# Per-channel histogram and attention gate: one loop for the middle quads, a shorter setup, and one bit field moved to ScalarE in the first stage

## Chip, cores and metric
The kernel runs on one core of one Trainium2 chip. The metric is the device time of one execution in microseconds. Three runs of the kernel before gave 3484.55, 3485.88 and 3487.24 us; the median is 3485.88 us. About 0.2% (7 us) is what a measurement of this kernel can tell from no change.

## What is computed
The input x has 16 images of 64 channels of 256 x 256 pixels, float32. The reference, cut to what matters:

```python
flat = x.reshape(B * C, H * W)
in_range = (flat >= 0.0) & (flat <= 255.0)
idx = clip((flat * (256 / 255.0)).astype(int32), 0, 255)
dominant = histogram(idx, weights=in_range).argmax()     # fullest bin of each (image, channel)
att = (floor(x) != dominant)                             # 0 or 1 for each pixel
a = relu(bn1(conv1_w @ att + conv1_b))                   # 64 -> 64 channels, 1x1
a = sigmoid(bn2(conv2_w @ a + conv2_b))                  # 64 -> 1 channel
return x * a
```

So every image is read twice: once for the histograms of its 64 channels, and again, when the fullest bins are known, for the gate. bn1 and bn2 are folded into weights and biases in a setup.

## The kernel before
**Items.** The histogram pass cuts an image into 16 items of 4 channels each, laid out as 128 partitions x 2048 elements. The second pass cuts it into 16 items of 4096 pixels of all 64 channels, also 128 x 2048. The second pass of image n runs beside the histogram pass of image n+1: the lags `L_LOAD1 = 0` to `L_TOTALS = 6` (histogram) and `L_LOAD2 = 20` to `L_OUT = 23` (gate) are counted in steps of one item. So in steps 0 to 20 there is only histogram work, in the middle both, and in the last 16 or so only gate work.

**Histogram item.** SyncE loads the item. ScalarE makes `quanta` (L314, the bin number scaled to 16 bits) and a mask of the values in range (`high`, L325). VectorE takes the low bits out of `quanta` (L462, to `low`), shifts `quanta` right by 11 in place to get the field of the high bits (L464), and shifts the mask by that field (L475, to `high`). ScalarE turns `low` into a power of two (L342). In the next step VectorE spreads `high` over 8 slots and `low` over 4 (L390, 12 operations a step) as one-hot codes of 8-bit floats, and TensorE counts pairs with 256 matmuls (L517). ScalarE empties the counts (`raw`, L304), and small operations sum them. ScalarE makes the next `quanta` only after the previous item's L475, since `quanta` is one buffer.

**Decision.** Once an image the VectorE finds the fullest bins in ten small operations (L439 to L456) and writes `edge`. It stands in step 1 of the quad with `oc.image` set.

**Gate item.** ScalarE makes `att` from x and `edge` (L296), VectorE compares it (L413), TensorE convolves (L556), ScalarE applies relu (L286), TensorE does the second convolution (L571), ScalarE the sigmoid (L278), VectorE multiplies x by the gate (L408) and SyncE stores.

**The order.** Each engine has its own program, written out by hand in `body`, which gives the four steps of a "quad"; semaphores tie the engines together. `quads` calls `body` for SyncE, ScalarE and VectorE. Quads that differ are written out; equal ones are in a loop of the hardware (`Fori`). For images 2 to 15 there is an outer loop (L74, 14 passes) that holds two written-out quads, the second with the decision, and an inner loop (L77) of two passes for the other two. TensorE has its own loops (`pairs`), which the change leaves alone. In the built program VectorE's inner loop is 115 instructions long and its outer loop 354, the inner one among them.

**Setup.** SyncE issues seven loads of constants and only then the first x. VectorE waits for all seven, then runs 19 small operations, each of which waits for the one before (`link`). Between them GpSimd raises two arrays to the power -0.5: `norm`, 2 columns (L260), and `rows`, 64 columns (L261). ScalarE waits for the end of the setup before its first item, and TensorE does too.

Of the kernel before, what the change touches and what calls it, by code (L numbers as in the profile page):

```python
# [4 lines left out]
C = 64  # L5
PIX = 256 * 256
P = 128
# [40 lines left out]
class Quad:  # L48


    def __init__(self, o, rep, image=None):
        self.o, self.rep, self.image = o, rep, image
# [11 lines left out]
def quads(eng, images, body):  # L64
# [53 lines left out]
def build(nc, x, w1t, w2r, par, keys_in, sel_in, gather_in, rows_in, out, bin_scale):  # L118
# [8 lines left out]
    with ctx:  # L127
# [34 lines left out]
        half = sb("half", [P, C], fp32)  # L162
        rows = sb("rows", [P, 2, C], fp32)
# [30 lines left out]
        SETUP = 19  # L194
# [18 lines left out]
        def _(sp):  # L213
            for dst, src in ((w_rest, w1t), (w2, w2r), (params, par)):
                sp.dma_start(dst[:, :], src).then_inc(consts_in, 16)
            sp.dma_start(rows[:, :, :].rearrange("p n k -> p (n k)"), rows_in).then_inc(consts_in, 16)
            sp.dma_start(keys[:, :, :].rearrange("p r k -> p (r k)"), keys_in).then_inc(consts_in, 16)
            sp.dma_start(sel[:, :, :].rearrange("p u k -> p (u k)"), sel_in).then_inc(consts_in, 16)
            sp.dma_start(gather32[:, 0:SLOTS * TROWS], gather_in).then_inc(consts_in, 16)

# [36 lines left out]
        @block.gpsimd  # L257
        def _(pool):
            pool.wait_ge(setup_dve, 4)
            nc.gpsimd.tensor_tensor(norm[:, 2:4], norm[:, 0:2], norm[:, 6:8], ALU.pow).then_inc(setup_pool, 1)  # L260
            nc.gpsimd.tensor_tensor(rows[:, 1, :], rows[:, 1, :], half[:, :], ALU.pow).then_inc(setup_pool, 1)  # L261

        @block.scalar
        def _(act):
            A = nc.scalar

            def body(oc):
                for j in range(STEPS):
                    hist, late, prep = oc.exists(j, L_HIST, n1), oc.exists(j, L_LATE, n1), oc.exists(j, L_PREP, n1)
                    conv, last = oc.exists(j, L_CONV, n1), oc.exists(j, L_OUT, n1)  # L270
                    busy = prep or hist

# [16 lines left out]
                    def halves():  # L289
                        e, k = oc.count(j, L_HALVES), buf2(j, L_HALVES)  # L290
                        act.wait_ge(x2_in[k], (oc.o + ((j - L_HALVES - k) // STEPS + 1)) * 32)
                        if oc.image is not None and j == L_HALVES % STEPS:
                            act.wait_ge(s_edge, oc.image * (P // R))
# [51 lines left out]
            act.wait_ge(setup_dve, SETUP)  # L345
# [3 lines left out]
        def _(dve):  # L349
# [9 lines left out]
            dve.wait_ge(consts_in, 16 * 7)  # L359
            link(V.tensor_scalar(norm[:, 0:2], both[:, 4, :], BN_EPS, None, ALU.add))  # L360
            link(V.memset(norm[:, 6:8], -0.5))
            link(V.memset(half[:, :], -0.5))
            link(V.tensor_scalar(rows[:, 1, :], rows[:, 1, :], BN_EPS, None, ALU.add))
            dve.wait_ge(setup_pool, 2)
            link(V.tensor_tensor(rows[:, 0, :], rows[:, 0, :], rows[:, 1, :], ALU.mult))
            link(V.tensor_tensor(w_rest[:, :], w_rest[:, :], rows[:, 0, :], ALU.mult))
            link(V.tensor_tensor(norm[:, 4:6], both[:, 1, :], norm[:, 2:4], ALU.mult))
            link(V.tensor_tensor(norm[:, 2:4], both[:, 3, :], norm[:, 4:6], ALU.mult))
# [23 lines left out]
            def body(oc):  # L392
                o = oc.o
                for j in range(STEPS):
# [3 lines left out]
                    busy = prep or hist  # L398
                    if hot:
# [10 lines left out]
                    def attention():  # L410
                        e, a = oc.count(j, L_HALVES), att[(j - L_HALVES) % 2]
                        dve.wait_ge(s_halves, e + 1)
                        V.tensor_scalar(a[:, :], a[:, :].bitcast(u16), 1.0, None, ALU.is_gt).then_inc(s_att, 1)  # L413

# [21 lines left out]
                    if decide and j == 1:  # L436
                        dve.wait_ge(s_sums, oc.image * DUETS)
                        for a, unit in ((0, 64.0), (1, 256.0 * 1024.0)):
                            V.scalar_tensor_tensor(  # L439
# [204 lines left out]
```

## Time and profile before

| what | value |
|---|---|
| median of 3 runs | 3485.88 us |
| the profiled execution's own time | 3485.17 us |
| its span in the trace | 3483.3 us |
| VectorE (DVE) busy | 3305.9 us, 95% |
| ScalarE (ACT) busy | 3229.8 us, 93% |
| TensorE (PE) matmuls busy | 3085.5 us, 89% |
| 16 DMA engines busy, q1 | 80.5% |
| TensorE clock granted, mean | 0.979 of full speed |

Busy time is the time in which an engine works on an instruction; register, branch, semaphore and DMA-issuing instructions are not in it. The time of an execution is 1.9 us longer than its span. DVE is VectorE, ACT is ScalarE, PE is TensorE, PEld its weight loads, POOL is GpSimd, SP is SyncE; a q behind an engine's name means its sequencer, which reads the program and hands work to the engine.

### The profile page before, as it was taken

To read this page: it belongs to the slowest core of one execution; us is meant where nothing else is said; L and a number is where in the kernel's file an instruction comes from. 1 tells how busy PE (TensorE), PEld (TensorE's weight loads), DVE (VectorE), ACT (ScalarE), POOL (GpSimd) and SP (SyncE) were. 2 spreads that over 40 slices of the span, in tenths; PEclk is the share of its full clock that TensorE was granted. 3 is DMA by queue.
4 is the path that set the end of the run, shared out by engine and by line. 5 is a ranking of instruction groups with operands and counts; after the bars stand their busy time and mean duration, and the time that the engine had idled before them with its cause. 6 is when DMAs were issued, how large, how long until landed. Compare 5 with 4: busy or idle time off the path is not lost.

```text
span 3483.3 us, 185878 instructions
## 1 busy us (share of the span) xinstructions
PE 3085.5 (89%) x80896; PEld 2408.3 (69%) x80896; DVE 3305.9 (95%) x5171; ACT 3229.8 (93%) x2818; POOL 11.4 (0%) x6
## 2 busy tenths in 40 slices
PE   4889899998999999899999999999899999999965
PEld 4867777776777777677777777777677777777731
DVE  7989999999999999999999999999999999999943
ACT  5679999999999999999999999999999999999976
POOL 1000000000000000000000000000000000000000
PEclk9999999999999999999999999999999999999987
DMA  3368888888888888888888888888888888888888
GB/s 117 109 170 232 241 240 247 239 245 235 248 247 232 249 231 250 238 239 242 241 246 235 249 245 232 250 233 249 239 244 244 236 246 229 252 244 234 223 223 228
DMA packets 259228, 807.59 MB, mean 232 GB/s; under 512 B 29296, under 2 KB 29552, under 8 KB 226288
## 3 DMA queue, kind: packets, MB, share of 16 engines
q1 hardware_dynamic: 259056, 805.98, 80.5%
q14 instruction: 148, 1.21, 0.1%
q8 instruction: 24, 0.39, 0.0%
HBM read 537.43 MB, written 268.44 MB: 231 GB/s over the span
## 4 chain that ended last, share of the span: by engine, by line
DVE 68%; issue 19%; PE 7%; DMA 3%; ACT 1%; SPq 1%; DVEq 1%; POOL 0%; ACTq 0%; POOLq 0%
DVE onehot_h L390 26%; DVE onehot_l L390 14%; DVE x L408 11%; DVE low L462 4%; DVE quanta L464 4%; DVE high L475 4%; PE counts L517 4%; DMA out_y<-x 2%; DVE att L413 2%; PE pre L556 1%; PE logit L571 1%; DVE parts L492 1%; ACT gate L278 1%; DVE sums L434 0%; SPq L237 0%
## 5 line engine op out<-in xcount | busy, mean ns | idle before, releaser
L517 PEld LDWEIGHTS counts<-onehot_l,onehot_h 128*128 128x128 fp8e5 x65536 | 1952.9, 98 | 226.9 <-issue 220.3
L517 PE MATMUL counts<-onehot_l,onehot_h 128*128 128x64 fp8e5 x65536 | 2013.6, 193 | 56.9 <-DVE onehot_l L390 45.9
L390 DVE TENSOR_SCALAR onehot_h<-high 128x2048 uint16<-128x2048 uint16 x2048 | 1288.4, 677 | 23.1 <-issue 16.8
L556 PE MATMUL pre<-att,w_part 64*64 64x512 bf16 x6144 | 454.7, 399 | 318.0 <-DVE att L413 266.9
L408 DVE TENSOR_TENSOR x<-x,gate 128x1024 f32<-128x1024 f32 x512 | 619.2, 1209 | 89.2 <-ACT gate L278 89.2
L390 DVE TENSOR_SCALAR onehot_l<-low 128x2048 uint16<-128x2048 uint16 x1024 | 653.5, 677 | 0.0
L286 ACT ACTIVATE hidden<-pre,norm 128x1024 f32<-128x1024 f32 x512 | 581.9, 1136 | 64.9 <-PE pre L556 63.8
L278 ACT ACTIVATE gate<-logit,norm 128x1024 f32<-128x1024 f32 x512 | 581.9, 1137 | 17.7 <-PE logit L571 16.4
L571 PE MATMUL logit<-hidden,w 64*64 64x512 f32 x4096 | 565.4, 621 | 3.9 <-issue 2.4
L296 ACT ACTIVATE att<-x,edge 128x2048 int16<-128x2048 f32 x256 | 516.4, 2017 | 21.1 <-DMA x<-in_x 17.9
L314 ACT ACTIVATE quanta<-x 128x2048 int16<-128x2048 f32 x256 | 496.3, 1938 | 11.9 <-DVE edge L379 10.1
L325 ACT ACTIVATE high<-x 128x2048 uint16<-128x2048 f32 x256 | 499.2, 1950 | 0.4 <-DVE onehot_l L390 0.4
L342 ACT ACTIVATE low<-low 128x2048 uint16<-128x2048 bf16 x256 | 494.0, 1930 | 0.0
L556 PEld LDWEIGHTS pre<-att,w_part 64*64 64x64 bf16 x6144 | 155.3, 108 | 437.5 <-issue 382.7
L304 ACT ACTIVATE raw<-counts 128x512 f32<-128x512 f32 x512 | 317.5, 620 | 120.2 <-PE counts L517 104.2
L475 DVE TENSOR_TENSOR high<-high,quanta 128x2048 uint16<-128x2048 uint16 x256 | 309.2, 1208 | 0.4 <-ACT high L325 0.4
L529 PEld LDWEIGHTS diag<-raw,sel 128*32 128x32 f32 x4096 | 99.8, 108 | 195.7 <-ACT raw L304 98.3
L571 PEld LDWEIGHTS logit<-hidden,w 64*64 64x64 f32 x4096 | 163.5, 138 | 96.4 <-issue 27.1
L413 DVE TENSOR_SCALAR att<-att 128x2048 bf16<-128x2048 uint16 x256 | 173.5, 678 | 31.6 <-ACT att L296 31.6
L462 DVE TENSOR_SCALAR low<-quanta 128x2048 uint16<-128x2048 uint16 x256 | 173.0, 676 | 2.5 <-ACT quanta L314 2.0
L464 DVE TENSOR_SCALAR quanta<-quanta 128x2048 uint16<-128x2048 uint16 x256 | 173.2, 677 | 0.0
L529 PE MATMUL diag<-raw,sel 128*32 128x128 f32 x4096 | 171.4, 282 | 0.3 <-issue 0.3
(35 smaller groups left out, 332.7 us busy)
## 6 DMA issues: line engine op xcount, KB each, us to landing
x<-in_x SPq DMA_DIRECT2D x256, 1024.0 KB, 5.5
x<-in_x SPq DMA_DIRECT2D x512, 512.0 KB, 6.4
out_y<-x SPq DMA_DIRECT2D x1024, 256.0 KB, 3.9
keys<-in_keys SPq DMA_DIRECT2D x1, 256.0 KB, 2.8
sel<-in_sel SPq DMA_DIRECT2D x1, 128.0 KB, 2.6
rows<-in_rows SPq DMA_DIRECT2D x1, 64.0 KB, 2.1
w_rest<-in_w1t SPq DMA_DIRECT2D x1, 32.0 KB, 1.9
w<-in_w SPq DMA_DIRECT2D x1, 32.0 KB, 1.9
```

What stands on the lines that cost most here:

```text
L278: A.activation(gate[s][:, :], logit[:, :], ACT.Sigmoid, bias=norm[:, 1:2]).then_inc(s_gate, 1)
L286: A.activation(hidden[s][:, :], pre[:, :], ACT.Relu, bias=norm[:, 0:1]).then_inc(s_hidden, 1)
L296: A.activation(att[(j - L_HALVES) % 2][:, :].bitcast(i16), x2[k][:, :], ACT.Identity, scale=2.0, bias=edge[:, 0:1]).then_inc(s_halves, 1)
L314: A.activation(quanta[:, :], src, ACT.Copy, scale=128.0 * bin_scale, bias=-0.5)\
L325: A.activation(high[b][:, :], src, ACT.Sign, scale=-1.0, bias=255.0 + 2.0 ** -16)\
L342: A.activation(low[b][:, :], low[b][:, :].bitcast(bf16), ACT.Copy, scale=2.0 ** 111)\
L390: return V.tensor_scalar(dst, src.rearrange("p (t u) -> p t u", u=U), abs(by), mask, op, ALU.bitwise_and)
L408: V.tensor_tensor(cols, cols, gate[s][:, :], ALU.mult).then_inc(s_product, 1)
L475: V.tensor_tensor(high[bp][:, :], high[bp][:, :], quanta[:, :].bitcast(u16), ALU.logical_shift_left).then_inc(s_high, 1)
L517: last = T.matmul(counts[h][:, WN * g:WN * (g + 1)], oh[:, WM * at:WM * (at + 1)], ol[:, WN * at:WN * (at + 1)], start=t % PACK == 0, stop ...
L556: last = T.matmul(pre[C * k:C * (k + 1), 512 * side:512 * (side + 1)], w_part[n][rows, :], att[b][rows, SUB * s + 512 * k:SUB * s + 512 * ...
L571: last = T.matmul(logit[C * side:C * (side + 1), 512 * k:512 * (k + 1)], w2[rows, :], hidden[s][rows, 512 * side:512 * (side + 1)], start= ...
```

## The change
There are three parts. First, the outer loop with its two written-out quads and its inner loop becomes one loop over all 56 middle quads with one body; the decision stands in it behind a condition on VectorE (`q % 4 == 1`), and ScalarE's wait for `edge` is made in every quad, with the number of the image worked out from q. Second, the setup: six loads of constants are issued from ScalarE's queue and the seventh (`rows`) is gone; SyncE begins with x; ScalarE waits for the setup only before its first gate item; GpSimd makes the 2-column power alone; VectorE makes the per-column factor from it by an addition, a 32 x 32 transpose and eight copies of 32 x 32, so the setup has 27 linked operations. Third, in the steps before the first gate item (`early`, 19 items), ScalarE makes the field of the high bits, right behind its mask, and VectorE's L464 is left out there.

```diff
     if images > 2:
-        with eng.Fori(2, images) as n:
-            body(Quad(n * QUADS, 2 * QUADS))
-            body(Quad(n * QUADS + 1, 2 * QUADS + 1, n))
-            with eng.Fori(2, QUADS) as q:
-                body(Quad(n * QUADS + q, 2 * QUADS + 2))
+        with eng.Fori(2 * QUADS, total) as q:
+            body(Quad(q, 2 * QUADS, (q - 1) // QUADS, (q - QUADS - 1) // QUADS, q % QUADS == 1))
...
-            pool.wait_ge(setup_dve, 4)
+            pool.wait_ge(setup_dve, 2)
             nc.gpsimd.tensor_tensor(norm[:, 2:4], norm[:, 0:2], norm[:, 6:8], ALU.pow).then_inc(setup_pool, 1)
-            nc.gpsimd.tensor_tensor(rows[:, 1, :], rows[:, 1, :], half[:, :], ALU.pow).then_inc(setup_pool, 1)
...
+            for dst, src in ((w_rest, w1t), (w2, w2r), (params, par)):
+                act.dma_start(dst[:, :], src).then_inc(consts_in, 16)
+            act.dma_start(keys[:, :, :].rearrange("p r k -> p (r k)"), keys_in).then_inc(consts_in, 16)
+            act.dma_start(sel[:, :, :].rearrange("p u k -> p (u k)"), sel_in).then_inc(consts_in, 16)
+            act.dma_start(gather32[:, 0:SLOTS * TROWS], gather_in).then_inc(consts_in, 16)
...
+                        if early:
+                            act.wait_ge(s_lowbits, ip + 1)
+                            A.activation(quanta[:, :], quanta[:, :], ACT.Copy, scale=2.0 ** -11,
+                                         bias=2.0 ** -12 - 0.5).then_inc(s_field, 1)
...
-            act.wait_ge(setup_dve, SETUP)
             quads(act, images, body)
...
+            link(V.memset(spread[:, 0, :], 0.0))
+            dve.wait_ge(setup_pool, 1)
             link(V.tensor_tensor(norm[:, 4:6], both[:, 1, :], norm[:, 2:4], ALU.mult))
+            link(V.tensor_scalar(spread[:, 0, :], spread[:, 0, :], norm[:, 4:5], None, ALU.add))
+            link(V.transpose(spread[:, 1, :], spread[:, 0, :]))
+            for q in range(P // R):
+                for n in range(2):
+                    link(V.tensor_copy(rows[R * q:R * (q + 1), R * n:R * (n + 1)], spread[R * n:R * (n + 1), 1, :]))
+            link(V.tensor_tensor(w_rest[:, :], w_rest[:, :], rows[:, :], ALU.mult))
...
                     if decide and j == 1:
+                        if oc.within is None:
+                            decision()
+                        else:
+                            with dve.If(oc.within):
+                                decision()
...
+                        if not early:
+                            V.tensor_scalar(quanta[:, :].bitcast(u16), quanta[:, :].bitcast(u16), 11, None,
+                                            ALU.logical_shift_right).then_inc(s_field, 1)
```

VectorE, the end of the outer loop over the images before, where the inner loop's jump stands right ahead of the outer one's:

```order
L413 TENSOR_SCALAR att<-att 128x2048 [waits halves_ready]
L390 TENSOR_SCALAR onehot_l<-low 128x256x8 x2
L492 SCALAR_TENSOR_TENSOR parts<-diag,parts 128x128 [waits big_ready]
L77 REGISTER_ALU
L77 COMPARE_AND_BRANCH
L74 REGISTER_ALU
L74 COMPARE_AND_BRANCH
```

The same engine now, in step 1 of the one body, where the decision stands behind its condition (the lines between are the decision's own operations):

```order
L463 COPY sums<-totals 32x64
L469 REGISTER_ALU
L469 COMPARE_AND_BRANCH
L422 ISA
L424 SCALAR_TENSOR_TENSOR sums<-sums,keys 32x256 [waits sums_ready]
L424 SCALAR_TENSOR_TENSOR sums<-sums,keys 32x256
L427 REGISTER_ALU
L428 TENSOR_REDUCE best<-sums 32x32 [waits key_ready]
```

The whole loop of VectorE, from L76's first to its last instruction, is 131 instructions long in the built program, and ends in one jump.

ScalarE, one histogram step of the first stage before (`high` is the mask, `low` the last operation of an item):

```order
L314 ACTIVATE quanta<-x_1 128x2048 [waits high_ready,x1_in1]
L325 ACTIVATE high<-x_1 128x2048 [waits onehots_ready]
L304 ACTIVATE raw<-counts 128x512 [waits diagonal_done,hist_done]
L339 ACTIVATE parts<-diag 128x128 [waits totals_done,diagonal_done]
L342 ACTIVATE low<-low 128x2048 [waits low_bits_ready]
```

And now:

```order
L313 ACTIVATE quanta<-x_1 128x2048 [waits high_ready,x1_in1]
L324 ACTIVATE high<-x_1 128x2048 [waits onehots_ready]
L328 ACTIVATE quanta<-quanta 128x2048 [waits low_bits_ready]
L303 ACTIVATE raw<-counts 128x512 [waits diagonal_done,hist_done]
L342 ACTIVATE parts<-diag 128x128 [waits totals_done,diagonal_done]
L345 ACTIVATE low<-low 128x2048 [waits low_bits_ready]
```

The new operation on `quanta` waits for VectorE's low bits, and the emptying of the counts, the `parts` and `low` of that step stand behind it.

## Rows read from the trace of the kernel before

**Rows 1.** The page, part 1: busy time, share of the span, instructions.
```profile
PE 3085.5 (89%) x80896; PEld 2408.3 (69%) x80896; DVE 3305.9 (95%) x5171; ACT 3229.8 (93%) x2818; POOL 11.4 (0%) x6
```
**Rows 2.** Windows by stage: us; busy PE, PEld, DVE, ACT, POOL; clock, DMA share, GB/s.
```profile
0.00:24.20 24.20, 0.00 (x0) 0.00 (x0) 3.33 (x19) 3.29 (x3) 11.43 (x6) 1.00 0.36 110
24.20:216.70 192.50, 155.10 (x4944) 148.34 (x4944) 190.10 (x321) 134.97 (x114) 0.00 (x0) 0.99 0.39 126
216.70:300.00 83.30, 70.57 (x1744) 53.88 (x1744) 70.94 (x111) 68.84 (x61) 0.00 (x0) 0.94 0.66 186
300.00:3300.00 3000.00, 2739.22 (x72808) 2156.64 (x72802) 2964.67 (x4631) 2894.37 (x2536) 0.00 (x0) 0.99 0.84 241
3300.00:3484.00 184.00, 120.58 (x1414) 49.42 (x1410) 76.87 (x93) 128.34 (x109) 0.00 (x0) 0.80 0.82 223
```
**Rows 3.** Waits of DVE from 300 to 3300 us: total us, times, longest.
```profile
DVE onehot_h L390 <- issue: 16.8, 13, 1.4
DVE x L408 <- ACT gate L278: 12.5, 16, 1.6
```
**Rows 4.** Timeline of DVE at the outer loop's jump: start, us, operation, idle before.
```profile
564.43 0.29 DVE L492 SCALAR_TENSOR_TENSOR parts<-diag,parts 128x128 f16<-128x128 f32 x1
566.15 1.29 DVE L390 TENSOR_SCALAR onehot_h<-high 128x2048 uint16<-128x2048 uint16 x2 [1.43 <-issue]
```
**Rows 5.** Timeline of DVE at the inner loop's jump.
```profile
513.62 0.28 DVE L492 SCALAR_TENSOR_TENSOR parts<-diag,parts 128x128 f16<-128x128 f32 x1
513.82 2.48 DVE L390 TENSOR_SCALAR onehot_h<-high 128x2048 uint16<-128x2048 uint16 x4
```
**Rows 6.** Line L77, the inner loop: DVE's sequencer, ns min/median/max, first and last.
```profile
L77 DVEq COMPARE_BRANCH  x28: 50/56/63, 511.0 to 3274.5; - x28
```
**Rows 7.** Timeline of all engines in the setup, 0 to 26 us.
```profile
3.56 0.43 SPq L219 DMA_DIRECT2D x<-in_gather  x1
...
6.72 0.17 DVE L360 TENSOR_SCALAR norm<-params 128x2 f32<-128x2 f32 x1 [6.72 <-DMA x<-in_gather]
...
7.51 0.70 POOL L260 TENSOR_TENSOR norm<-norm 128x2 f32<-128x2 f32 x1 [7.07 <-DVE rows L363]
8.19 10.55 POOL L261 TENSOR_TENSOR rows<-rows,half 128x64 f32<-128x64 f32 x1
10.82 1.28 ACT L314 ACT_TABLE_LOAD   x1 [10.82 <-DMA x<-in_x]
18.85 0.23 DVE L365 TENSOR_TENSOR rows<-rows 128x64 f32<-128x64 f32 x1 [11.41 <-POOL rows L261]
...
22.19 1.91 ACT L314 ACTIVATE quanta<-x 128x2048 int16<-128x2048 f32 x1 [10.08 <-DVE edge L379]
...
24.20 0.69 DVE L462 TENSOR_SCALAR low<-quanta 128x2048 uint16<-128x2048 uint16 x1 [2.05 <-ACT quanta L314]
```
**Rows 8.** Windows: nine tenths of the steady part of the first stage.
```profile
100.00:190.00 90.00, 77.91 (x2533) 74.33 (x2533) 90.00 (x153) 63.08 (x55) 0.00 (x0) 1.00 0.30 106
```
**Rows 9.** Timeline of one step of the first stage, 136 to 147 us.
```profile
135.97 1.90 ACT L314 ACTIVATE quanta<-x 128x2048 int16<-128x2048 f32 x1
...
136.53 2.48 DVE L390 TENSOR_SCALAR onehot_h<-high 128x2048 uint16<-128x2048 uint16 x4
...
137.77 1.90 ACT L325 ACTIVATE high<-x 128x2048 uint16<-128x2048 f32 x1
138.94 0.68 DVE L462 TENSOR_SCALAR low<-quanta 128x2048 uint16<-128x2048 uint16 x1
139.54 0.67 DVE L464 TENSOR_SCALAR quanta<-quanta 128x2048 uint16<-128x2048 uint16 x1
140.14 2.48 DVE L390 TENSOR_SCALAR onehot_h<-high 128x2048 uint16<-128x2048 uint16 x4
...
146.29 2.48 DVE L390 TENSOR_SCALAR onehot_h<-high 128x2048 uint16<-128x2048 uint16 x4
```
**Rows 10.** Waits of DVE from 24 to 216 us.
```profile
DVE onehot_h L390 <- PE counts L517: 1.6, 2, 0.9
```

More of the change, by code:

```diff
@@ L48, with __init__ @@
 class Quad:
-    def __init__(self, o, rep, image=None):
-        self.o, self.rep, self.image = o, rep, image
+    def __init__(self, o, rep, image=None, before=None, within=None):
+        self.o, self.rep, self.image, self.within = o, rep, image, within
+        self.before = image - 1 if before is None and image is not None else before
     def count(self, step, lag):
@@ L115, in pairs, with build @@
     body(Pair(end + many + 3, end + many + 3))
-def build(nc, x, w1t, w2r, par, keys_in, sel_in, gather_in, rows_in, out, bin_scale):
+def build(nc, x, w1t, w2r, par, keys_in, sel_in, gather_in, out, bin_scale):
     fp32, bf16, fp16 = mybir.dt.float32, mybir.dt.bfloat16, mybir.dt.float16
@@ L161, in build @@
         w_rest = sb("w_rest", [P, C], fp32)
-        half = sb("half", [P, C], fp32)
-        rows = sb("rows", [P, 2, C], fp32)
+        spread = sb("spread", [P, 2, R], fp32)
+        rows = sb("rows", [P, C], fp32)
         w_part = [sb(f"w_part{i}", [P, C], bf16) for i in range(3)]
@@ L193, in build @@
         block = ctx.enter_context(nc.Block())
-        SETUP = 19
+        SETUP = 27
         BIG, SMALL = 0, 1
@@ L213, in _ @@
         def _(sp):
[L214 to L219, printed above, removed]
             def store(oc, j, lag, s):
@@ L271, in body @@
                     busy = prep or hist
+                    early = not oc.at_least(j, L_HALVES, 0)
                     def sigmoid(s, lag):
@@ L291, in halves @@
                         act.wait_ge(x2_in[k], (oc.o + ((j - L_HALVES - k) // STEPS + 1)) * 32)
+                        if not oc.at_least(j, L_HALVES, 1):
+                            act.wait_ge(setup_dve, SETUP)
                         if oc.image is not None and j == L_HALVES % STEPS:
@@ L398, in body @@
                     busy = prep or hist
+                    early = not oc.at_least(j, L_HALVES, 0)
                     if hot:
@@ L413, in attention, with decision @@
                         V.tensor_scalar(a[:, :], a[:, :].bitcast(u16), 1.0, None, ALU.is_gt).then_inc(s_att, 1)
+                    def decision():
+                        dve.wait_ge(s_sums, oc.image * DUETS)
+                        for a, unit in ((0, 64.0), (1, 256.0 * 1024.0)):
+                            V.scalar_tensor_tensor(
+                                out=by_part(sums, a), in0=by_part(sums, a), scalar=unit, in1=by_part(keys, a),
+                                op0=ALU.mult, op1=ALU.add).then_inc(s_key, 1)
+                        dve.wait_ge(s_key, oc.image * 2)
+                        V.tensor_reduce(best[0:TROWS, :], sums[0:TROWS, :, :], axis=AX.X, op=ALU.max).then_inc(s_best, 1)
+                        dve.wait_ge(s_best, oc.image)
+                        V.transpose(turned[:, :], best[:, :]).then_inc(s_turned, 1)
+                        dve.wait_ge(s_turned, oc.image)
+                        V.tensor_reduce(kmax[:, :], turned[:, :].rearrange("r (s m) -> r s m", s=SLOTS),
+                                        axis=AX.X, op=ALU.max).then_inc(s_kmax, 1)
+                        dve.wait_ge(s_kmax, oc.image)
+                        V.tensor_scalar(kbin[:, :], kmax[:, :], 255, 255, ALU.bitwise_and, ALU.bitwise_xor)\
+                            .then_inc(s_kbin, 1)
+                        dve.wait_ge(s_kbin, oc.image)
+                        if oc.rep > QUADS + 1:
+                            dve.wait_ge(s_halves, oc.before * ITEMS)
+                        for q in range(P // R):
+                            V.tensor_scalar(edge[R * q:R * (q + 1), :], kbin[:, q % 2:q % 2 + 1], -2.0, -0.5,
+                                            ALU.mult, ALU.add).then_inc(s_edge, 1)
                     def high_words(first, end):
```

33 lines of the change are left out of this document (2 added, 31 removed).

## The prediction

> **What bounds the kernel now.** I read the page's busy times first [rows 1]: VectorE works 95% of the span, ScalarE 93%, TensorE 89%. An average over stages with different limits says little, so the windows by stage come next [rows 2]. Before 24.2 us nothing useful runs but two ScalarE operations: this is the setup. From 24.2 to 216.7 us, histograms alone, VectorE works 190.1 of 192.5 us and ScalarE only 135.0: VectorE is the bound and ScalarE has room. From 300 to 3300 us VectorE works 2964.7 of 3000 us and ScalarE 2894.4: VectorE is still the bound, with some 106 us of room on ScalarE. In the last 184 us VectorE works 76.9 us and the chain of the gate items sets the pace; the change doesn't touch it. So a microsecond taken off VectorE before 3300 us should come off the end.
>
> What is VectorE's idle time in the middle? The waits [rows 3] name two causes: 16.8 us in 13 stalls ended by "issue", that is, no semaphore was late, and 12.5 us waiting for the gate. The timeline puts such a stall at the outer loop's jump back [rows 4]: the last operation of a pass ends at 564.72, the first of the next starts at 566.15 after 1.43 us idle. At the inner loop's jump back [rows 5] the next operation starts at 513.82, 0.20 us after the start of the 0.28 us one before it: no idle at all, though the sequencer takes its jumps there too, 28 of them in about 56 ns each [rows 6]. So a jump back over 115 instructions is free and one over 354 costs 1.29 us on average; the 14 passes have 13 such jumps.
>
> **The change part by part.**
>
> *One loop.* It removes the 13 long jumps: 16.8 us of VectorE's time, all in a stage where VectorE is the bound. It makes 55 jumps back over 131 instructions. The nearest row is the inner loop's, 115 instructions, which is free [rows 5]; the other end is the outer one's, 1.29 us each. I take nothing, since 131 is much nearer to 115; the other end is a rival below. New on VectorE are a register operation and a conditional jump in each quad, 56 times, and a second jump behind the decision, 14 times. They are the sequencer's, at about 56 ns [rows 6], and stand behind queued one-hot operations of 0.60 us each; where the decision's last short operations leave little queued, some 0.1 us can show. Between nothing and 56 x 0.06 = 3.4 us I take 1.0 us. ScalarE's wait for `edge` in quads without a decision asks for a value already reached: nothing. Sum 15.8 us.
>
> *The setup.* Before, VectorE starts at 6.72, 3.2 us after the last load is issued [rows 7]. GpSimd's 2-column power takes 0.70 us, its 64-column one 10.55 us, and VectorE waits for it until 18.85. From there 15 linked operations run to 22.19, 0.22 us each. ScalarE then makes `quanta` and VectorE's first large operation starts at 24.20. Now the long power is gone. Two linked operations (0.4 us), the short power (0.7) and 0.1 for the handover come first, then 24 linked operations at 0.22 us, 5.3 us: 6.5 us from the constants' landing. ScalarE no longer waits for the setup, so the mask and `quanta` lie beside it: x landed at 10.82 before, behind all constants, and 1.9 us of `quanta` would end at 12.7 at the latest.
>
> When do the constants land? The last is now issued half a microsecond earlier, so at the best 6.2; at the worst they share the way with x until both are in, 10.8, where x alone ended before [rows 7]. I take 7.5, near the lower end since all constants are half a megabyte and each load of x is 1 MB. VectorE's first large operation then starts at 7.5 + 6.5 = 14.0: 10.2 us earlier, between 6.9 and 11.5. The Trainium skill speaks against this edit ("DMA: Bandwidth & Descriptors", Issuing engines are not separate DMA queues): DMAs started by ScalarE and by SyncE run on the same 16 engines and interleave. Taken at its hardest, constants last, this gives the 10.8, a sum smaller by 3.3 us and a time of about 3456; the rows before can't show it, since all loads were issued by SyncE.
>
> *The field on ScalarE.* L464 goes from 19 items. In a steady step it takes VectorE from 139.54 to 140.14, 0.60 us [rows 9]. In its place ScalarE runs one more operation of about 1.90 us, as L314 and L325. Does ScalarE have the room? In 90 us of the steady part it works 63.08 us, TensorE 77.91 and VectorE all 90 [rows 8]; for the step of 9.76 us of [rows 9] that is 6.8 us, with the new one 8.7, against a step of 9.16. TensorE needs 8.4. So both just fit.
>
> And in order? A step begins at 136.53. The low bits end 3.09 us into it, the mask 3.14 us, so the field would run from 3.1 to 5.0. VectorE's shift now comes after four one-hot operations from 139.54, that is at 5.4. The field is in time by 0.4 us. But a step shorter by 0.6 us leaves TensorE's counts, which ScalarE empties ahead of `quanta`, up to 0.6 us later in the next step, so between nothing and 0.2 us of wait may show in each step. The first two items have no work to hide it: the shift waits for 1.9 us on ScalarE where L464 took 0.6, up to 1.3 us, and I take a loss of 1.0 over both. The other 17 items give 17 x 0.60 = 10.2. VectorE waited for TensorE's counts twice [rows 10] and would wait 0.6 us more each time: 1.2 less. Of the possible 17 x 0.2 = 3.4 us I take 0.5. Sum 8.5 - 1.0 = 7.5 us, between 3.3 and 10.
>
> *The sum.* 15.8 + 10.2 + 7.5 = 33.5 us. Against the profiled execution's 3485.17 that gives 3451.7. The median of the runs is 3485.88, 0.7 above it, so I predict 3452 us, 1.0% less. What a measurement of this kernel can tell from no change is about 0.2%, 7 us.
>
> **The rivals.**
>
> *The one body is too long for a free jump (slower).* The trace shows 115 free and 354 not; the limit lies between. If it lies below 131, or if this loop lies badly, all 55 jumps back cost 1.29 us: 71 us, where 16.8 were. With the other 17.7 us kept and the 1.0 for the condition, the time is 3485.9 - 17.7 - 16.8 + 1.0 + 71 = 3523. For it: 131 is more than any length that the rows show as free. Against: it is 14% more, the condition's jump goes forward over 14 instructions only, and ScalarE's and SyncE's loops get no longer than theirs were. It decides from 0.6 us a jump on; below that the kernel is no slower. The Trainium skill ("Runtime: NRT & Kernel Launch", Instruction fetch mechanics) says that a taken jump whose target isn't in the window of two pages must wait for a fetch, and that prefetch is only sequential; a page is 256 instructions there. By it a loop of 131 fits, but one that crosses a page's end could lose its first page to the prefetch, which is this rival, with its 3523 us. Chance 6%.
>
> *ScalarE or TensorE binds in the first stage.* 8.7 and 8.4 us of 9.16 leave little, and the operations stand in a fixed order. If the step stays near 9.7 us, the part gives nothing or costs its 1.0: about 3461. The overlap within the step speaks against it. Chance 8%.
>
> *The stalls only hid another wait.* If the 16.8 us come back as a wait for the gate, which is there already with 12.5 us [rows 3], the loop gives nothing: about 3468. Against it: ScalarE is busy 96.5% of the middle against VectorE's 98.8% [rows 2], and its work would still fit after the cut of 0.6%. Chance 5%.
>
> *The clock's dips fall elsewhere.* TensorE's granted clock is 0.99 in the middle and VectorE waits for the gate about once an image, 16 times. With images of another length these waits may thin out or double: 12.5 us either way, 3440 to 3465. As a change of more than 8 us I give it 5%.
>
> **How the numbers follow.** The forecast has 76%, with a range of its own of 3444 to 3460 from the bounds of the setup (+3.3, -1.3), of the field (+4.2, -2.5) and of the condition (+2.4, -1.0), not all at once. The whole range is 3442 to 3465: it takes in ScalarE binding and most of the clock's share, and leaves out the long jumps, most of the hidden wait and the tails, under 2 in 10. Faster by over 0.2% (below 3478.9) are all cases but the first rival and an unknown one: 91%. Within 0.2%, where only part of the jumps stall: 3%. Slower: 6%.
>
> **What would show it.** In the new profile: VectorE's first large operation at 14 us; its row of waits for "issue" gone or below 2 us; steps of about 9.2 us before the first gate item, with VectorE busy almost all of it and a 1.9 us operation on `quanta` by ScalarE; the last 184 us as before; the time of an image in the middle shorter by 1.3 us. A stall at each jump back, a step above 9.6 us, constants that land after 9 us, or a gate wait that has grown by more than 8 us would show the step that failed. A time above 3470 us would make the prediction wrong in its largest term.

## The result, and the profile after

Six runs of the changed kernel gave a median of 3465.47 us (3463.52 to 3469.67), six of the kernel before beside them 3485.22 us (3482.26 to 3488.07): a ratio of 0.9944, with a 95% interval of 0.9931 to 0.9956. The forecast was 3452 us with a range up to 3465: the sign was right, the gain of 19.8 us was three fifths of the 33.5 us in the sum, and the time is 0.5 us above the range. The profiled execution took 3465.19 us, with a span of 3463.4 us.

The page's first part and its rows for the largest constant and for the one that lands last (`in_gather`), after (behind each: KB, and median us from issue to landing); the first part for before stands ahead of the prediction:
```profile
PE 3091.9 (89%) x80896; PEld 2418.0 (70%) x80896; DVE 3295.3 (95%) x5160; ACT 3260.4 (94%) x2837; POOL 0.9 (0%) x5
...
keys<-in_keys ACTq DMA_DIRECT2D x1, 256.0 KB, 7.2
...
x<-in_gather ACTq DMA_DIRECT2D x1, 32.0 KB, 6.9
```
ScalarE has 30.6 us more work than before and VectorE 10.6 us less [rows 1]. The windows by stage (us; busy PE, PEld, DVE, ACT, POOL; clock, DMA share, GB/s), to set against [rows 2]:
```profile
0.00:17.07 17.07, 0.00 (x0) 0.00 (x0) 4.71 (x27) 4.99 (x3) 0.90 (x5) 1.00 0.61 213
17.07:204.00 186.93, 155.90 (x4944) 148.99 (x4944) 178.53 (x300) 163.84 (x132) 0.00 (x0) 0.99 0.38 122
204.00:290.00 86.00, 72.16 (x1787) 54.98 (x1788) 73.66 (x115) 71.56 (x62) 0.00 (x0) 0.94 0.68 186
290.00:3280.00 2990.00, 2745.62 (x72725) 2162.75 (x72722) 2960.41 (x4627) 2890.74 (x2532) 0.00 (x0) 0.99 0.84 242
3280.00:3464.00 184.00, 118.26 (x1452) 51.31 (x1448) 78.01 (x94) 129.31 (x111) 0.00 (x0) 0.82 0.82 224
```
In the middle VectorE is still idle for 2990.0 - 2960.4 = 29.6 us, where it was idle for 35.3 before. The stalls are gone, and something came in their place. The waits of VectorE from 300 to 3250 us (total us, times, longest), to set against [rows 3]:
```profile
DVE x L414 <- ACT gate L275: 22.9, 14, 1.8
DVE edge L441 <- DVE kbin L435: 2.5, 14, 0.2
```
No wait for "issue" is left, but the wait for the gate has grown from 12.5 to 22.9 us.

Where each microsecond went is read from two marks that both kernels have: VectorE's shift of the mask (L475 before, L489 after) in a given item, and the first reduction of a decision (L443, L428). The table gives the start of each in both traces.

| mark | before | after | gained so far | gained here | forecast here |
|---|---|---|---|---|---|
| first large operation | 24.20 | 17.07 | 7.1 | 7.1 | 10.2 |
| shift, first item | 25.93 | 19.81 | 6.1 | -1.0 | -1.0 |
| shift, 19th item | 201.52 | 189.77 | 11.75 | 5.6 | 8.5 |
| second decision | 424.5 | 412.7 | 11.8 | 0 | 0 |
| last decision | 3335.3 | 3316.4 | 18.9 | 7.1 | 15.8 |
| end | | | 19.9 | 1.0 | 0 |

The largest miss by far is the middle, 8.7 of 13.6 us. The reductions of the 14 decisions in it give the time of an image. Their group (ns of one, shortest, median and longest; first and last start), before and then after:
```profile
L443 DVE TENSOR_REDUCE best<-sums x14: 673/674/676, 424.5 to 3136.2; 32x32 f32<-32x512 f32 x14
```
```profile
L428 DVE TENSOR_REDUCE best<-sums x14: 674/674/676, 412.7 to 3117.2; 32x32 f32<-32x512 f32 x14
```
Before, an image takes (3136.2 - 424.5) / 13 = 208.6 us, and single ones 208.0 to 209.5. After, the first two in the row take 207.1 and 207.0 us, a little less than the 208.6 - 15.8 / 13 = 207.4 us that the prediction's sum asks, and then each of the other eleven takes 208.21 to 208.22 us.

What happens in such an image? The timeline right behind a decision, after (start, us, engine, line, operation, and the idle time before it):
```profile
2076.08 0.67 DVE L428 TENSOR_REDUCE best<-sums 32x32 f32<-32x512 f32 x1
...
2087.43 1.50 PE L570 MATMUL pre<-att,w_part 64*64 64x512 bf16 x12 [3.92 <-DVE att L419]
...
2089.05 1.12 ACT L283 ACTIVATE hidden<-pre,norm 128x1024 f32<-128x1024 f32 x1 [2.53 <-PE pre L570]
...
2090.57 5.14 PE L531 MATMUL counts<-onehot_l,onehot_h 128*128 128x64 fp8e5 x128
...
2098.68 1.22 DVE L414 TENSOR_TENSOR x<-x,gate 128x1024 f32<-128x1024 f32 x1 [1.81 <-ACT gate L275]
```
The decision holds back the next image's `att`, and TensorE waits for it for 3.92 us. The convolution that follows takes 1.50 us, where others take 0.84, and the counts 5.14 us instead of 3.91; ScalarE waits 2.53 us for the first of the two, and 1.8 us reach VectorE as a wait for the gate. The windows around it show why (columns as above):
```profile
2076.80:2080.20 3.40, 3.40 (x79) 2.05 (x75) 3.03 (x11) 3.11 (x4) 0.00 (x0) 1.00 0.83 209
2083.10:2086.50 3.40, 0.41 (x15) 0.29 (x10) 3.40 (x5) 3.40 (x3) 0.00 (x0) 1.00 0.61 154
2086.50:2093.30 6.80, 5.87 (x72) 3.70 (x73) 6.80 (x13) 3.75 (x4) 0.00 (x0) 0.50 0.96 230
2093.30:2096.70 3.40, 3.40 (x97) 2.83 (x98) 3.40 (x5) 1.07 (x3) 0.00 (x0) 1.00 0.35 54
```
TensorE is busy for 0.41 us of 3.4, and then its granted clock stands at 0.50, that is at 1.2 GHz, for 6.8 us, until 2093.30. The same place in the trace of before, in the timeline:
```profile
2104.57 0.95 PE L556 MATMUL pre<-att,w_part 64*64 64x512 bf16 x12 [3.89 <-DVE att L413]
...
2114.67 1.22 DVE L408 TENSOR_TENSOR x<-x,gate 128x1024 f32<-128x1024 f32 x1 [0.66 <-ACT gate L278]
```
and in windows:
```profile
2101.80:2105.20 3.40, 0.63 (x12) 0.48 (x16) 3.40 (x6) 1.91 (x2) 0.00 (x0) 1.00 0.65 166
2105.20:2108.60 3.40, 3.40 (x40) 1.75 (x33) 3.40 (x7) 2.43 (x3) 0.00 (x0) 0.50 0.98 263
2108.60:2112.00 3.40, 3.40 (x113) 3.24 (x114) 3.40 (x6) 1.86 (x2) 0.00 (x0) 1.00 0.60 122
```
TensorE's idle time is the same 3.9 us, but the low clock lasts 3.4 us there, and the gate is late by 0.66 us. A dip is such a stretch of low clock. So both kernels pay for a dip behind each decision; what differs is its length. Over the 14 images, in us, with the dip's start counted from the decision:

| kernel | dips of 3.4 us | dips of 6.8 us | time of an image |
|---|---|---|---|
| before | 12 images, start 10.99 to 12.18, gate late by 0.57 to 0.70 | 2 images, start 10.01, gate late by 1.64 | 208.0 to 209.5 |
| after | first 2 images, start 11.50 and 12.61, gate late by 0.69 and 0.60 | the other 12, start 10.40 to 10.42, gate late by 1.79 to 1.81 | 207.1, 207.0, then 208.21 |

Ten more images with the longer dip, at some 1.15 us each, are 11.5 us, and the two that had it before wait 0.16 us more each; two other dips of before, 154 us behind a decision with a wait of 0.77 us each, are gone. That is 10.3 us, of the 10.4 by which the row has grown.

The theory from here on: the long jumps' stalls were a real loss and went; but once an image took about 207.0 us, the dip moved against the work to where it lasts 6.8 us and costs 1.1 us more an image, and there it stays. The rival: 208.2 us is what VectorE, ScalarE and the transfers need for an image without the stalls, and the dip is beside the point.

### The profile page after: what moved, and what is told of

Read it like the earlier page. It is cut to its first block, busy times and chain, and to the rows that moved or that the text cites. A ratio compares the mean times of both kernels' runs of the same rounds, so it can differ in the third digit from the quotient of the medians.

```text
span 3463.4 us, 186317 instructions
## 1 busy us (share of the span) xinstructions
PE 3091.9 (89%) x80896; PEld 2418.0 (70%) x80896; DVE 3295.3 (95%) x5160; ACT 3260.4 (94%) x2837; POOL 0.9 (0%) x5
## 4 chain that ended last, share of the span: by engine, by line
DVE 66%; issue 20%; PE 8%; DMA 3%; ACT 2%; DVEq 1%; SPq 1%; ACTq 0%; POOLq 0%
DVE onehot_h L395 25%; DVE onehot_l L395 14%; DVE x L414 11%; PE counts L531 5%; DVE low L475 4%; DVE quanta L478 4%; DVE high L489 3%; DMA out_y<-x 2%; DVE att L419 2%; PE pre L570 1%; PE logit L585 1%; DVE parts L506 1%; ACT gate L275 1%; ACT quanta L328 0%; DVE sums L463 0%
## 5 line engine op out<-in xcount | busy, mean ns | idle before, releaser
L489 DVE TENSOR_TENSOR high<-high,quanta 128x2048 uint16<-128x2048 uint16 x256 | 309.2, 1208 | 4.9 <-ACT quanta L328 4.9
L475 DVE TENSOR_SCALAR low<-quanta 128x2048 uint16<-128x2048 uint16 x256 | 172.9, 675 | 0.5
L478 DVE TENSOR_SCALAR quanta<-quanta 128x2048 uint16<-128x2048 uint16 x237 | 160.1, 676 | 0.0
```

The source lines that it names most:

```text
L489: V.tensor_tensor(high[bp][:, :], high[bp][:, :], quanta[:, :].bitcast(u16), ALU.logical_shift_left).then_inc(s_high, 1)
```

## The experiments

Each is timed beside the kernel before, whose medians were 3483.32 us for the first four rows, 3482.58 for the next four and 3484.20 for the last four. The ratio is taken over all runs of a kernel and not from the medians, so the two can disagree by some 2 us. No kernel leaves a part of the computation out; the added operations write where their result is overwritten or not read.

| run | median us | ratio to before, 95% | time of an image, us |
|---|---|---|---|
| x_fill | 3438.28 | 0.9873 [0.9858, 0.9888] | 206.29 |
| x_pad | 3467.39 | 0.9957 [0.9944, 0.9971] | 207.4 twice, then 208.21 |
| x_consts | 3462.46 | 0.9941 [0.9928, 0.9955] | 207.0, 207.9, up to 208.2 |
| x_loop_only | 3476.64 | 0.9987 [0.9978, 0.9996] | 207.1, 207.0, then 208.2 |
| x_before_fill | 3475.22 | 0.9982 [0.9973, 0.9991] | 207.6 to 208.7, mean 208.35 |
| x_loop_fill | 3451.54 | 0.9911 [0.9896, 0.9926] | 206.25 |
| x_nofield_fill | 3444.77 | 0.9888 [0.9872, 0.9903] | 206.2 to 206.3 |
| x_fill_consts | 3435.70 | 0.9868 [0.9853, 0.9883] | 206.2 to 206.3 |
| x_fill_off | 3473.91 | 0.9971 [0.9962, 0.9981] | 208.66 |
| x_pad4 | 3469.00 | 0.9957 [0.9941, 0.9974] | 208.25 |
| x_pad4_fill | 3456.60 | 0.9921 [0.9904, 0.9937] | 207.48 |
| x_two | 3440.81 | 0.9875 [0.9859, 0.9892] | 206.33 |

**x_fill: TensorE kept busy behind the decision.** The kernel after, with seven more matmuls once an image, in the gap in which TensorE waits for `att`. They write to `pre`, which the convolution behind them overwrites.
```diff
-        body(Pair(r, many + 4))
+        body(Pair(r, many + 4, r % many == 3))
...
+                        if oc.fill is not None and j == 0:
+                            with pe.If(oc.fill):
+                                pe.wait_ge(s_hidden, oc.count(j, L_CONV) * 2)
+                                for _ in range(FILL):
+                                    T.matmul(pre[0:TROWS, 0:256], sel[:, 0, :], ..., start=True, stop=True)
                         conv1(0)
```


> The changed kernel; TensorE runs 7 extra float32 matmuls (32 x 256, result overwritten) once an image, in the 3.9 us in which it waits for the first att behind the decision. Nothing is left out. Theory A (the gate waits of the middle come from the dips of the granted clock that follow this idle stretch, and the dips hold the image at 208.2 us): the dips of the middle go, the gate waits of the middle fall from 22.9 us to under 8 us, an image takes 206.2 to 207 us, the time is 3440 to 3450 us. Theory B (the long jumps' 16.8 us only hid a wait for ScalarE, whatever the clock): gate waits stay near 22.9 us, time 3465 us or up to 10 us more for the added matmuls.

Work was added, and the kernel became 27 us faster (25 by the ratios to the kernel before), a little more than the 15 to 25 us expected. The timeline at the gap, and the windows behind it:
```profile
2069.21 3.20 PE L595 MATMUL pre<-sel 128*32 128x256 f32 x14
2073.07 0.84 PE L571 MATMUL pre<-att,w_part 64*64 64x512 bf16 x12 [0.66 <-DVE att L420]
```
```profile
2069.00:2073.00 4.00, 3.36 (x20) 1.49 (x16) 4.00 (x6) 3.17 (x3) 0.00 (x0) 1.00 0.65 159
2073.00:2080.00 7.00, 6.92 (x168) 4.99 (x168) 7.00 (x12) 5.08 (x5) 0.00 (x0) 1.00 0.87 214
```
The convolution starts as late as ever, since `att` is no earlier, but at full clock, in 0.84 us. No image of the middle has a dip, no wait for the gate is left, and the decisions come
```profile
L429 DVE TENSOR_REDUCE best<-sums x14: 673/674/676, 411.4 to 3093.2; 32x32 f32<-32x512 f32 x14
```
206.29 us apart. So 208.2 us is not what the engines need, and the rival falls. The sum agrees with the images of the kernel after: 206.3 us and the wait behind the short dip, 0.6 or 0.7, make 207.0, and with the 1.80 behind the long one 208.1, of the 208.2 measured.

**x_fill_off: the same matmuls in another place.** In x_fill `r % many == 3` becomes `r % many == 7`, which puts the filler half an image away from the decision.

> A control: the same 7 extra matmuls once an image, but half an image away from the decision, where TensorE does not stand idle. Theory A (what counts is to fill the idle stretch behind the decision): dips of 6.8 us stay, an image stays at 208.2 us, the time is 3464 to 3470 us. If the extra work as such lifts the clock: dips go and the time is near 3438 us.

The dips behind the decision are back in every image, so it is the place that takes them away, not the added matmuls or the conditional jump. They are not those that were expected: 3.4 us long mostly and 6.8 us twice, with an image of 208.66 us and a time above the 3470 expected. Here the matmuls delay something themselves: of the 32.0 us that VectorE waits for the gate in the middle, 14 x 1.44 = 20.2 us stand some 124 us behind the decision, right behind the added matmuls and at full clock.

**x_pad: a little more work for VectorE.** The kernel after, with one small operation in the last step of each quad of the middle.
```diff
+                    if oc.within is not None and j == 3:
+                        V.tensor_scalar(spread[:, 1, :], spread[:, 0, :], 1.0, None, ALU.mult)
```


> The changed kernel with one needless VectorE operation (128 x 32, some 0.2 us) in step 3 of each of the 56 middle quads: 0.6 to 0.9 us an image, 8 to 13 us in all. Theory A (the image is held at 208.2 us by the dips, some 1.1 us above what it needs): the dips get shorter or come later, the time stays within 4 us of the changed kernel's 3465 us, and the time of an image stays at 208.2 us. Theory B (plain bound by VectorE and a fixed gate wait): 8 to 13 us slower, 3474 to 3478 us, an image 208.9 us.

The operation turned out to cost only 0.09 us, so 0.35 us an image. The first two images show it (207.4 us for 207.1), and from the third on an image takes 208.21 us, exactly as without it; the wait for the gate is 19.1 us instead of 22.9. Most of the added 4 to 5 us was taken out of that wait. The dip didn't get shorter or come later, as had been expected: it is still 6.8 us long, but starts 9.7 us behind the decision instead of 10.4, and the gate is late by 1.5 us instead of 1.8. Slower work doesn't lengthen such an image, and by the same token the faster work of the change didn't shorten it.

**x_pad4 and x_pad4_fill: more of it, with and without the filler.** Four such operations of 8 columns each in place of one, in the kernel after and in x_fill.
```diff
+                    if oc.within is not None and j == 3:
+                        for k in range(4):
+                            V.tensor_scalar(spread[:, 1, 8 * k:8 * (k + 1)], spread[:, 0, 8 * k:8 * (k + 1)], 1.0, None, ALU.mult)
```


> The changed kernel with four needless VectorE operations (128 x 8 each) in step 3 of each middle quad: about 1.4 us an image, 20 us in all if each is like the one before it in the other run (0.09 us). Theory A: up to 1.15 us an image are absorbed by the dips, so an image takes 208.2 to 208.5 us and the time is 3466 to 3472 us. If VectorE's work simply adds: 3485 us.

> The same four operations a quad in the changed kernel with the extra matmuls. Theory A: with no dips in the middle nothing absorbs them: an image goes from 206.3 to 207.7 us, the time from 3438 to 3456 to 3460 us, dips stay away. If the first run of this pair is cheap because the operations hide somewhere in the step: this one stays at 3438 to 3442 us too.

The decisions in x_pad4 and then in x_pad4_fill:
```profile
L428 DVE TENSOR_REDUCE best<-sums x14: 674/674/674, 413.1 to 3120.3; 32x32 f32<-32x512 f32 x14
```
```profile
L429 DVE TENSOR_REDUCE best<-sums x14: 674/674/674, 412.2 to 3109.5; 32x32 f32<-32x512 f32 x14
```
With the filler the pads cost 207.48 - 206.29 = 1.19 us an image and 18.3 us in all (17 by the ratios). Without it the same pads cost 3.5 us in all (4.5 by the ratios, whose intervals overlap): an image takes 208.25 us instead of 208.21. In x_pad4 the dip is 3.4 us long again, starts 11.7 to 11.3 us behind the decision, and the wait for the gate is down to
```profile
DVE x L414 <- ACT gate L275: 9.5, 14, 0.7
```
1.2 us of work an image took the place of 1.15 us of waiting behind the longer dip. This is the change's own loss run backwards.

**x_loop_only: one loop, nothing else of the change.** The kernel before, with
```diff
-        with eng.Fori(2, images) as n:
-            body(Quad(n * QUADS, 2 * QUADS))
-            body(Quad(n * QUADS + 1, 2 * QUADS + 1, n))
-            with eng.Fori(2, QUADS) as q:
-                body(Quad(n * QUADS + q, 2 * QUADS + 2))
+        with eng.Fori(2 * QUADS, total) as q:
+            body(Quad(q, 2 * QUADS, (q - 1) // QUADS, (q - QUADS - 1) // QUADS, q % QUADS == 1))
```


> The kernel before with the one loop alone; setup and the field of the high bits as before. The waits of VectorE for issue (16.8 us) go in any case. Theory A: the image goes to 208.2 us from 208.5 on average once the dips have grown to 6.8 us; gain of 3 to 9 us, time 3476 to 3482 us; gate waits of the middle above 20 us. If the loop gives its full cut: 3469 to 3471 us, gate waits 12.5 us.

The loop alone shows the same: no wait for "issue", 23.2 us for the gate, images of 207.1, 207.0 and then 208.2 us with dips of 6.8 us. So neither the setup nor ScalarE's field is behind it. The loop alone is worth 6.7 us between the medians, and 1.4 to 7.7 us by the interval of its ratio. Its eleven times fall in two groups, six from 3475.6 to 3476.6 us and five from 3479.4 to 3481.5; the trace is of the first, and what the others did isn't known.

**x_before_fill and x_loop_fill: the loop with the dips filled.** The filler of x_fill in the kernel before, and in x_loop_only.

> The kernel before with the same 7 extra matmuls of TensorE behind each decision of the middle. Theory A (dips cost the kernel before some 0.9 us an image): dips of the middle go, an image takes 207.6 us (206.3 and the 1.29 us of the long jump) in place of 208.5, the time falls by 10 to 14 us to 3470 to 3474 us. If the dips cost it nothing: no change, 3483 us.

> The kernel before with the one loop and the extra matmuls. Theory A: with no dip to absorb it, the loop gives its whole cut, 15 to 18 us against the kernel before with the matmuls; an image takes 206.3 us. Theory B (the long jump hid another wait): gain under 8 us as in the pair without the matmuls.

In x_loop_fill an image took 206.25 us without a dip, as expected. x_before_fill missed its expectation: an image took 208.35 us, not 207.6. The dips behind the decision are gone, but 11 of the 14 images have another, some 152 us behind it, 11 to 12 us behind the long jump's stall. At that place TensorE waits 2.58 us for `att`, where it waits 1.03 in x_loop_fill, and the filler isn't there (timeline, then windows):
```profile
574.61 0.84 PE L557 MATMUL pre<-att,w_part 64*64 64x512 bf16 x12 [2.58 <-DVE att L414]
```
```profile
569.00:575.50 6.50, 3.92 (x120) 3.56 (x120) 6.50 (x11) 6.08 (x5) 0.00 (x0) 1.00 0.83 273
575.50:578.90 3.40, 3.40 (x44) 1.88 (x36) 3.40 (x9) 2.96 (x3) 0.00 (x0) 0.50 0.99 274
```
VectorE's waits in x_before_fill, from 300 to 3250 us:
```profile
DVE onehot_h L391 <- issue: 16.5, 13, 1.4
DVE x L409 <- ACT gate L279: 7.4, 11, 0.8
```
The two images with the jump and without such a dip took 207.65 us, what was expected of all. The loop thus takes away more than its stalls here: 3475.22 - 3451.54 = 23.7 us, more than the 15 to 18 expected, and 16.5 + 7.4 less the 2.5 us of the new wait for `kbin` is 21.4. In the kernel before, with its long jumps, the filler was worth only 3 to 9 us by the interval of the ratio.

**x_nofield_fill: the field back on VectorE.** x_fill with
```diff
-                    early = not oc.at_least(j, L_HALVES, 0)
+                    early = False
```
in ScalarE's and VectorE's program.

> The changed kernel with the extra matmuls, and with the field of the high bits back on VectorE in all items. Steps of the first stage 9.76 and 9.89 us. By the trace of the changed kernel the field on ScalarE is worth 5.5 us less the 1.0 us of the start: slower than the changed kernel with the matmuls by 4 to 6 us (3442 to 3445 us). By the prediction's sum it would be 7.5 us.

The medians differ by 3444.77 - 3438.28 = 6.5 us, but the intervals of the two ratios overlap, and the traces put only 3.7 us of it into the field's own stage, by the 19th item. Another 5.1 us arise between the first decision and the second, where the field is made the same way in both kernels: that stretch took 219.1 us here and 214.0 in x_fill, and between 214.0 and 219.1 in the fourteen traces of this case, with other dips of the clock in it. What is left between x_loop_fill and this kernel is the setup: 3451.54 - 3444.77 = 6.8 us by the medians, 8.2 at the 19th item. The setup and the field together, x_loop_fill against x_fill, are 13.3 us by the medians, 11.9 at the 19th item.

**x_consts and x_fill_consts: the constants back on SyncE's queue, ahead of x.** In the kernel after, and in x_fill, the six `dma_start` go from ScalarE's program to the head of SyncE's.

> The changed kernel with the six loads of constants back on SyncE's queue, ahead of x. If the constants were late only because x's loads interleave with them: they land at 6.0 to 6.5 us in place of 10.6, x at 10 to 10.5, VectorE's first large operation starts at 12.3 to 13 in place of 17.07, and the time falls by 4 to 5 us (3461 us). If the loads themselves are slow when issued late or the first x then binds: it starts above 14 and the gain is under 3 us. The dips may change it by some us either way.

> The changed kernel with the extra matmuls and the constants first on SyncE's queue. With no dips in the middle that could absorb it, the 3.6 us that the start gains should reach the end: 3433 to 3436 us against the 3438 of the one with the matmuls alone. If they don't, the passage before 300 us absorbs them.

The timeline of x_consts:
```profile
6.32 0.17 DVE L362 TENSOR_SCALAR norm<-params 128x2 f32<-128x2 f32 x1 [6.32 <-DMA x<-in_gather]
...
10.57 1.91 ACT L313 ACTIVATE quanta<-x 128x2048 int16<-128x2048 f32 x1 [8.54 <-DMA x<-in_x]
```
The constants land at 6.32 instead of 10.63 us, and the first large operation starts at 12.8 instead of 17.07. x lands 4.3 us later, `quanta` ends just ahead of the setup, and the mask behind it comes later: 0.7 us of the gain are lost by the first shift, which leaves 3.6. Without the filler 3.2 us of it are there at the first decision, 0.9 at the second and 0.5 at the last. So most is lost in the stretch between the first two, which took 218.1 us for 215.8, and little in the images of 208.2 us; the median fell by 3 us, not by the 4 to 5 expected, and by the ratios hardly at all. With the filler 5.3 us are left at the last decision, and the profiled span is 3432.3 us against 3436.2; the intervals of the two ratios overlap, so the clocked times alone don't tell the two apart. Its median, in the range expected, is the lowest of all, 1.3% below the kernel before.

**x_two: two quads a pass.** x_fill with a loop of 28 passes of 244 instructions on VectorE.
```diff
-        with eng.Fori(2 * QUADS, total) as q:
-            body(Quad(q, 2 * QUADS, (q - 1) // QUADS, (q - QUADS - 1) // QUADS, q % QUADS == 1))
+        with eng.Fori(QUADS, total // 2) as h:
+            body(Quad(h * 2, 2 * QUADS))
+            body(Quad(h * 2 + 1, 2 * QUADS + 1, h // 2, (h - 2) // 2, h % 2 == 0))
```


> The changed kernel with the extra matmuls, its middle loop with two quads a pass: 28 passes of 244 instructions on VectorE in place of 56 of 131. It tells where a jump back begins to cost, between 131 (free) and 354 (1.29 us). If 244 is free: no waits for issue, 3437 to 3440 us. If it costs like the long one: 27 stalls, 35 us, 3470 to 3480 us with dips back. Anything between would show a partial stall.

No wait for "issue" and 206.33 us an image: a jump back over 244 instructions is as free as one over 131. The condition on the other quad is gone too, and an image is no shorter than x_fill's 206.29 by that, so the conditions that I costed at 1.0 us cost too little to see. The median is 0.8 us above the range expected; in the traces 5.0 us lie between the first and second decision again.

## Why the prediction was right in sign and off in size

**VectorE bounds the kernel before 3300 us.** Right in the first stage. In the middle it was true of the work, but not of what a microsecond off VectorE brings: x_pad and x_pad4 show that 0.35 us an image can be added there for nothing and 1.2 us for 0.04.

**The long jumps.** Right that the 13 stalls go, that 131 instructions are free, and that the condition costs little. The new wait of `edge` for `kbin` is 0.18 us in each decision. The rival of a loop that is too long is out, up to 244 instructions. The Trainium skill ("Runtime: NRT & Kernel Launch", Instruction fetch mechanics) says that a taken jump stalls when its target has left the window of two blocks of 256 instructions. The free lengths of these runs agree: 115, 131 and 244. So can the 354 at 1.29 us a jump, though two blocks could hold it; no run varied where a loop lies.

**The step that failed is "Sum 15.8 us", with its assumption that all of the stall comes off the end.** The step behind it is that a microsecond taken off VectorE before 3300 us comes off the end, with the waits for the gate left at 12.5 us. The trace showed 7.1 us in the middle, and x_loop_only about as much for the loop alone. The rest was turned into a wait for the gate, 22.9 us for 12.5, behind a dip of TensorE's clock that had grown from 3.4 to 6.8 us. That is the gate wait grown by more than 8 us that the prediction had named as a sign of a failed step. Two of my rivals had a piece of this. "The stalls only hid another wait" named the wait, and its 3468 lies nearer to the result than the forecast, but it tied the wait to ScalarE's load, which is not its cause: in x_fill the wait is gone with the same work on ScalarE. "The clock's dips fall elsewhere" named the cause, with 3465 as its worst, but at 5%. The trace of before had both lengths, with 0.6 us of wait behind the one and 1.64 us behind the other (the longest of [rows 3]), and the longer one in all 14 images could have been summed. I counted the waits for the gate and did not look at the length of the dip ahead of each.

**The setup: 7.1 instead of 10.2 us.** The work behind the constants took the 6.5 us that I had worked out (10.63 to 17.07), and `quanta` lay beside it. The mis-sized term is the landing: 10.63 us, not 7.5. The last load, `in_gather`, was issued at 3.72 us, not half a microsecond earlier than the 3.56 of before, and landed 6.9 us later. I took the near end because the constants are small, and the trace gave the far one: the load of `keys` took 7.2 us from ScalarE's queue, with the 1 MB loads of x under way, and 2.8 us ahead of them in SyncE's; for `in_gather` it was 6.9 and 3.1. The Trainium skill's rule that I weighed against it ("DMA: Bandwidth & Descriptors", Issuing engines are not separate DMA queues) agrees with this trace: its hardest case gave 10.8 us. x_consts shows what it cost, 4.3 us at the first large operation and 3.6 at the first shift.

**The field on ScalarE: 5.6 - 1.0 = 4.6 us instead of 7.5.** The start's loss of 1.0 us was right. The steady steps did fall, to between 9.17 and 9.42 us. VectorE's waits from 25 to 215 us, to set against [rows 10]:
```profile
DVE onehot_h L395 <- PE counts L531: 3.0, 2, 1.7
DVE high L489 <- ACT quanta L328: 2.9, 9, 0.6
```
The row of 2.9 us is what I had put at 0.5, between nothing and 3.4: it came out near the far end. The mechanism is the one named, in a step of the timeline:
```profile
149.10 0.68 DVE L475 TENSOR_SCALAR low<-quanta 128x2048 uint16<-128x2048 uint16 x1
149.71 2.48 DVE L395 TENSOR_SCALAR onehot_h<-high 128x2048 uint16<-128x2048 uint16 x4
150.36 1.90 ACT L328 ACTIVATE quanta<-quanta 128x2048 int16<-128x2048 int16 x1
152.37 1.23 DVE L489 TENSOR_TENSOR high<-high,quanta 128x2048 uint16<-128x2048 uint16 x1 [0.19 <-ACT quanta L328]
```
ScalarE's mask ends 0.7 us behind the low bits, the field follows at once, and the shift finds it 0.19 us late. The two waits for TensorE's counts grew by 1.4 us, for the 1.2 in the sum, and behind a dip of the clock at 89.7 us two steps took 11.6 and 10.0 us. The mechanism was right and the sum was too large: by the 19th item the field gave 4.6 us here and 3.7 in the pair with the filler (at their worst, the sum's terms make 10.2 - 1.2 - 3.4 - 1.3 = 4.3, not the 3.3 stated). That the medians of that pair lie 6.5 us apart, near the 7.5, is luck.

**The last 184 us** were to stay as they were, and gave 1.0 us. They are full of dips in either kernel (granted clock 0.80 and 0.82), and no run here tells apart what moved them.

**What stays open.** What decides whether the clock's dip behind a decision lasts 3.4 or 6.8 us is not settled. The traces show that its start shifts against the decision from image to image, that the dips of 6.8 us start 9.7 to 10.54 us behind it and those of 3.4 us 10.58 to 12.6 us (the two close ends are both from x_fill_off), and that images with the longer one come 208.2 us apart in four kernels with different work. Why just this distance holds is not shown, as no experiment varied it alone. Nor is it shown what moves the stretch between the first and second decision from 214.0 to 219.1 us; a difference of a few microseconds between two kernels' total times can come from there, and the images of the middle are the safer measure.

## What to carry to other kernels

Where an engine idles once in each pass of a loop and its clock falls behind that, time the loop with the gap filled with harmless matmuls before any saving elsewhere is judged: here the same one loop was worth 5 to 7 us without the filler and 24 us with it, and 1.2 us of added work an image cost about 4 us without it and 18 us with it. In a row of waits, a total that grows by as much as another shrinks points to such a dip; look at the length and place of the low clock in single passes, not at a stage's mean of 0.99. Put the matmuls into the gap itself: in another place they took no dip away and made VectorE wait for them. And small loads that something waits for belong ahead of the large ones in the order of issue; a queue of another engine doesn't put them ahead.

## What the runs showed of the hardware

- Seven added fp32 matmuls, 3.2 us of TensorE an image in a gap of 3.9 us, made the kernel 25 to 27 us faster; the same matmuls elsewhere took no dip away and made VectorE wait 1.44 us more an image.
- With the clock's dips in it, a loop held one period, 208.21 us to 0.01, over eleven passes; without them it took 206.29 us, as steadily.
- Behind a stall of VectorE at a jump, 1.0 to 1.4 us, TensorE stood idle for 2.1 to 2.6 us, and its clock came down 11 to 12.4 us after the stall at 11 of the 13 jumps of x_before_fill; at the other two, with 2.5 us idle, it didn't.
- A jump back over 244 instructions of VectorE was free, one over 354 cost 1.29 us on average [rows 3].
